# Eight adapter gathers on one queue: ScalarE issues all of layer 1's A rows

### What is the reference?

```
# layer 0
h = einsum(einsum(x, B0[ids0]), A0[ids0])          # rank 16, 8 adapters
x = x + h @ W0.T + b0 + ((h @ A) * p_mix) @ Bmat * 0.5   # p_mix from a softmax gate
# layer 1
h = x @ Wb.T + bb + einsum(einsum(x, A1[ids1]), B1[ids1])  # rank 16, 32 adapters
a_s = max(abs(h), axis=-1) / 127
x = x + (round(h / a_s) @ W8.T) * a_s * weight_scale
```

### What does the change do?

SP no longer issues the gathers for sequences 0 to 3. ACT issues all eight, in order, where it issued 4 to 7: after its copies of the chosen A0 factors and before its wait for B0. SP's wait for the ids moves down to its next use of them, the gathers of B1.

```
--- before.py
+++ after.py
@@ -237,10 +237,6 @@
             load_w0(4)
             load_w0(5)
             sp.dma_start(early_s[:, :], early).then_inc(early_in, 16)
-            sp.wait_ge(ids_in, 16)
-            for b in range(KH):
-                adapter = sp.value_load(ids_s[0:1, NB + b:NB + b + 1], min_val=0, max_val=NA1 - 1)
-                sp.dma_start(rows_of(a1_rows, b), A1[bass.ds(adapter, 1)].rearrange("a r d -> (a r) d")).then_inc(a1_in, 16)
             for row in (2 * RZ, 3 * RZ):
                 sp.dma_start(bb_in[row:row + 1, :], bb.rearrange("(o n) -> o n", o=1)).then_inc(bb_loaded, 16)
             sp.wait_ge(rows_zero, 1)
@@ -257,6 +253,7 @@
             for i in range(2 * KH):
                 half, rows, cols = wb_part(i)
                 sp.dma_start(wb_raw[:, rows, cols], Wb[half, :, rows, :]).then_inc(wb_in[i], 16)
+            sp.wait_ge(ids_in, 16)
             for b in range(NB):
                 adapter = sp.value_load(ids_s[0:1, NB + b:NB + b + 1], min_val=0, max_val=NA1 - 1)
                 sp.dma_start(rows_of(b1_raw, b), B1[bass.ds(adapter, 1)].rearrange("a r d -> (a r) d")).then_inc(b1_in, 16)
@@ -393,7 +390,7 @@
             for b in range(KH, NB):
                 last = nc.scalar.copy(a0_s[:, :, b, :], a0_raw[:, bass.ds(chosen[b - KH], 1), :, :].rearrange("p a k r -> p (a k) r"))
             last.then_inc(a0_picked_act, 1)
-            for b in range(KH, NB):
+            for b in range(NB):
                 adapter = act.value_load(ids_s[0:1, NB + b:NB + b + 1], min_val=0, max_val=NA1 - 1)
                 act.dma_start(rows_of(a1_rows, b), A1[bass.ds(adapter, 1)].rearrange("a r d -> (a r) d")).then_inc(a1_in, 16)
 
```

More of the change, by code:

```diff
@@ L239, in _ @@
             sp.dma_start(early_s[:, :], early).then_inc(early_in, 16)
[L240 to L243, removed]
             for row in (2 * RZ, 3 * RZ):
```

### What does the profiler show before the change?

One profiled execution on the slowest core, in us unless ns is written; L12 is line 12 of the kernel. 1 busy time (PEld: TensorE's weight loads), 2 busy tenths in 40 slices (PEclk: granted clock), 3 DMA queues, 4 the chain that ended last, 5 costly groups with the idle time before them and its releaser, 6 DMA issues.

```text
span 328.1 us, 5298 instructions
## 1 busy us (share of the span) xinstructions
PE 314.9 (96%) x2063; PEld 260.3 (79%) x2063; DVE 145.3 (44%) x323; ACT 75.8 (23%) x160; POOL 91.9 (28%) x84
## 2 busy tenths in 40 slices
PE   6879998999999999999999999999999999999994
PEld 6347677778888888888888878888888888888894
DVE  6131379945351824164325424361527052805064
ACT  2111188323121402131122103130213021401010
POOL 3034000614020631244032603170307030622045
PEclk9979999999999999999999999999999999999998
DMA  7999972192513231623233323233224311131114
GB/s 228 362 343 406 385 251 71 32 338 63 88 32 130 47 104 60 147 56 106 64 100 83 102 87 96 68 78 128 70 93 73 137 32 66 30 92 31 65 34 192
DMA packets 32111, 40.76 MB, mean 124 GB/s; under 512 B 18885, under 2 KB 19141, under 8 KB 31960
## 3 DMA queue, kind: packets, MB, share of 16 engines
q1 hardware_dynamic: 14920, 33.88, 31.3%
q10 hardware_dynamic: 17024, 4.46, 7.7%
q0 software_dynamic: 144, 2.10, 1.7%
HBM read 23.85 MB, written 8.39 MB: 98 GB/s over the span
## 4 chain that ended last, share of the span: by engine, by line
PE 87%; DVE 3%; SPq 3%; DMA 2%; issue 1%; POOL 1%; ACT 1%; POOLq 0%; DVEq 0%
PE pY L959 16%; PE pY L961 16%; PE pY L960 16%; PE acc L1016 15%; DMA a_rows<-in_A_dram 2%; PE pY L970 2%; PE pG L936 2%; PE pY L994 2%; PE pG L937 2%; PE pY L861 1%; PE acc L826 1%; PE pG L826 1%; PE acc L959 1%; PE acc L960 1%; PE acc L961 1%
## 5 line engine op out<-in xcount | busy, mean ns | idle before, releaser
L959 PE MATMUL pY<-wb_hi,x1h 128*128 128x512 f32 x224 | 89.4, 399 | 0.0
L961 PE MATMUL pY<-wb_hi,x1h 128*128 128x512 f32 x224 | 87.5, 391 | 0.0
L960 PE MATMUL pY<-wb_lo,x1h 128*128 128x512 f32 x224 | 87.5, 390 | 0.0
L353 POOL TENSOR_TENSOR x1h<-xr,x1h 128x512 fp32r<-128x512 f32 x30 | 39.6, 1340 | 96.7 <-ACT x1h L451 96.7
L360 POOL TENSOR_TENSOR xr<-scaled,xr 128x512 f32<-128x512 f32 x28 | 35.7, 1286 | 108.3 <-DVE scaled L753 108.3
L730 DVE TENSOR_REDUCE mag<-pY 128x1 f32<-128x512 f32 x30 | 20.6, 689 | 78.5 <-PE pY L994 78.5
L1016 PE MATMUL acc<-a_t,w_t 128*128 128x256 bf16 x448 | 51.3, 273 | 0.0
L961 PEld LDWEIGHTS pY<-wb_hi,x1h 128*128 128x128 f32 x224 | 42.1, 188 | 9.1
L959 PEld LDWEIGHTS pY<-wb_hi,x1h 128*128 128x128 f32 x224 | 42.2, 188 | 8.0
L960 PEld LDWEIGHTS pY<-wb_lo,x1h 128*128 128x128 f32 x224 | 42.2, 188 | 7.7
L1016 PEld LDWEIGHTS acc<-a_t,w_t 128*128 128x128 bf16 x448 | 43.2, 98 | 6.5 <-issue 1.4
(11 more groups left out here) (174 smaller groups left out, 311.8 us busy)
## 6 DMA issues: line engine op xcount, KB each, us to landing
xr<-in_x_dram SPq DMA_DIRECT2D x16, 512.0 KB, 4.2
out_dram<-xr SPq DMA_DIRECT2D x15, 512.0 KB, 3.1
w_t<-in_W_dram SPq DMA_DIRECT2D x8, 512.0 KB, 10.0
wb_raw<-in_Wb_dram SPq DMA_DIRECT2D x8, 512.0 KB, 12.7
xst<-in_x_dram SPq DMA_DIRECT2D x6, 512.0 KB, 11.0
w_t<-in_W_dram POOLq DMA_DIRECT2D x1, 2048.0 KB, 8.8
lora_r<-b SPq DMA_DIRECT2D x24, 64.0 KB, 2.5
r<-ub SPq DMA_DIRECT2D x21, 64.0 KB, 2.4
```

The source lines that it names most:

```text
L353: nc.gpsimd.tensor_tensor(x1h[:, t % 3, ks, 1, :], xr[(t // 2) % 3][:, t % 2, ks, :], x1h[:, t % 3, ks, 0, :].bitcast(F32), ALU.subtract). ...
L959: nc.tensor.matmul(y_bank(t, half)[:, :], hi, wb_hi[:, k, cols], start=(k == 0), stop=False)
L960: nc.tensor.matmul(y_bank(t, half)[:, :], hi, wb_lo[:, k, cols], start=False, stop=False)
L961: nc.tensor.matmul(y_bank(t, half)[:, :], lo, wb_hi[:, k, cols], start=False, stop=False)
```

### What were the times without the change?

| what | value |
|---|---|
| median time | 330.37 us |
| profiled execution, time | 329.89 us |
| profiled execution, span | 328.1 us |
| PE busy | 314.9 us (96%) |
| DVE busy | 145.3 us (44%) |
| ACT busy | 75.8 us (23%) |
| POOL busy | 91.9 us (28%) |
| chain that ended last, by engine | PE 87%, DVE 3%, SPq 3%, DMA 2%, issue 1%, others 3% |
| transfers, mean over the span | 124 GB/s |
| transfers, 10 to 17 us | 335 GB/s, the 16 transfer engines busy throughout |
| TensorE's wait for the A1 rows | 2.4 us, from 16.82 to 19.19 us |

### What was expected?

TensorE, waiting for the last gather of layer 1's A rows, was taken to set the end. The last landing 2.1 us later, added to 330.4 us, gave 332.4 us; likeliest 332.2 us, range 330.2 to 333.7 us.

### What happened to the run time?

Change in run time: +1.2%.

The changed kernel takes 333.17 us (median of 4 runs, 332.72 to 333.49) beside 329.53 us of the kernel before (4 runs, 328.19 to 330.78): a ratio of 1.0117, 95% interval 1.0084 to 1.0149. It is slower by about 1.2%. The profiled execution took 332.72 us, 2.83 us more than that of the kernel before, and its span is 330.9 us beside 328.1 us.

The account below looks back on a forecast made before the run.

Parts of the forecast that it names:

- the sum: Whole kernel: 330.4 us before plus 2.1 us for the later last landing, given as 332.4 us.
- the likeliest case: Whole kernel: the single most likely time, put at 332.2 us.
- What bounds the kernel there: TensorE before the A1 row transposes: idles 2.4 us for the last gather; later landing reaches the end almost whole.
- The landing: Last A1 gather: lands 6.8 us after issue, at 21.3 us, 2.1 us later than before.
- SP's x loads: The x pieces on SP: in flight some 4.5 us sooner, so the transfer engines stay full.
- The way to a faster end: ACT's last gather: without W0 transfers queued ahead it lands in 3.5 us, at 18.0 us; kernel 329.2 us.

### Why was the prediction right, and which term it missed?

**Direction and size.** The prediction was 332.2 us, in a range of 330.2 to 333.7 us; the kernel took 333.17 us, inside the range. It had given "slower by over 1%" 13% and "within 1%" 85%. The measured 1.17% has an interval of 0.84% to 1.49%, on both sides of that bound. The delay was forecast at 2.1 us; the two traces show 2.83 us. Counted from the 330.37 us that the forecast started from, the measured time is 2.80 us more. Two slips of the sum are small: 330.4 and 2.1 make 332.5 and not 332.4, and (9.5 - 5.7) / 3 is 1.27 and not 1.26. That the likeliest case was put at 332.2 us, below the sum, has no reason in it.

**What bounds the kernel there: right.** TensorE waits for the eight gathers of the A rows, 2.4 us before and 4.7 us after the change (TensorE's waits, before and then after: total in us, times, longest):

```profile
PE pG L885 <- DMA a_rows<-in_A_dram: 2.4, 1, 2.4
```

```profile
PE pG L882 <- DMA a_rows<-in_A_dram: 4.7, 1, 4.7
```

Everything behind it is one chain, as the prediction said: the delay is 2.83 us at 26.42 us, where the transposes and the four matmul instructions behind them end, and 2.8 us at the end of the span.

**The main cause: the id reads and issues of eight gathers, one after the other on ACT.** Reading one id into a register and issuing one gather took ACT 1.30 us on average (eight issues from 5.60 to 14.68 us). Before, two engines shared this, and the last issue was at 11.10 us. With the eight gathers on ACT but at constant addresses, so that the reading of the ids is left out, the issues came 0.66 us apart, the last landed at 16.3 us, while TensorE was still at work on the product ahead of the transposes (to 16.8 us), and the kernel took 328.47 us. That is a ratio of 0.9983 to the kernel before, which took 329.86 us in that session, instead of 1.0117: the whole loss is gone, though each gather took as long to land (5.5 to 6.9 us) as in the changed kernel (5.6 to 6.7 us). The prediction put the last issue at 14.5 us; it was at 14.68 us, with one pause of 0.38 us ahead of the seventh that nothing in the profile explains.

The Trainium skill says on its page "DMA: Bandwidth & Descriptors", section "Issuing engines are not separate DMA queues", that transfers issued from several engines share the same 16 transfer engines, and that issuing from more than one saves only the sequencer's time, "which is usually small relative to the DMA itself". The trace agrees on what is saved, but not that it is small here: 9.08 us pass from the first issue to the last of eight gathers, more than the 5.6 to 6.7 us that each gather takes to land.

**The landing: right, in part by luck.** The prediction took 6.8 us from the last issue to landing; it was 6.75 us. So the last landing, forecast at 21.3 us, came at 21.43 us. The 6.8 us were chosen between the 5.1 and 7.7 us of two gathers of before and not worked out, so that they came out to 0.05 us is luck: with 5.1 us the landing would have been forecast 1.7 us earlier, with 7.7 us 0.9 us later. The prediction held that SP's x loads, in flight some 4.5 us sooner, would keep the transfer engines full; they were 5.2 us sooner. They are not what sets the landing: with them held back to their old place the last gather still landed 7.08 us after its issue, and the kernel took 332.68 us, 2.82 us above the 329.86 us of the kernel before in the same session.

**The way to a faster end did not come.** The strongest one that the prediction named was ACT's last gather landing within 3.5 us, as the first load of A0 does, for lack of W0 transfers ahead of it in its queue, and a time of 329.2 us. No gather of the changed kernel landed in under 5.6 us.

**The missed term: the clock behind the wait.** The sum passed the later landing on to the end unchanged. In fact, in the two traces, TensorE comes back from the wait at 1.2 GHz, and stays there longer after the longer wait. The eight transposes of the A rows and the four matmul instructions behind them took 1.97 + 2.44 = 4.41 us before and 1.97 + 2.97 = 4.94 us after: 0.53 us more. With 36 transposes whose results nothing reads put into the wait, the clock stayed at 2.4 GHz, the two groups took 1.10 + 1.72 = 2.82 us, and the kernel 331.70 us, though the rows landed no sooner. So the half clock costs about 1.6 us before the change and 2.1 us after it. 2.29 us of later start and 0.53 us of clock make the 2.83 us within rounding.

The Trainium skill says on its page "TensorE: Matmul & The Clock Gate", section "Part 1: The HAM clock gate", that the halved clock is the default and that activity releases it. The rows at this wait agree: 0.50 on coming back from it, 1.00 throughout where it was filled. A fall of the clock with TensorE busy, as the last section shows one, is not what that sentence tells of.

**What stays open.** The medians differ by 3.64 us, 0.8 us more than the traces; the traced 2.83 us, a ratio of about 1.0086, lies near the lower end of the interval. The granted clocks of the runs point to a reason. Of the 31 runs of the kernel before in the session of the experiments, 18 have a mean clock of 0.989 to 0.994 and a median span of 328.4 us, and 13 have 0.997 or more and 326.6 us, 1.8 us less; the traced one, at 0.992 and 328.1 us, is like the 18. All four runs of the changed kernel lie at 0.988 to 0.990. The 1.8 us are about what the half clock behind the wait costs before the change, 1.6 us by the working above. So in the 13 the clock probably did not fall there, and against such a run the change costs more than 2.83 us. No such run was traced, so this is not shown.

### What carries over to other kernels?

When transfers with addresses read at run time are put on one engine, count that engine's own sequence first: reads and issues, one after the other, to the last issue, and only then the landing. Here each gather cost 1.3 us of sequence, half of it for reading its id, so splitting them four and four over two engines was worth 2.3 us in the landing, while six on ACT and two on SP took the same time as four and four (330.06 us, ratio 1.0000). Ask too what comes next on the path: with constant addresses the transposes and the matmuls behind them ended 4.2 us earlier than before the change, but the last x piece landed only at 31.25 us, and 1.5 us of the gain went there. Add to a longer wait of TensorE what the half clock takes behind it; it was 0.53 us on 2.29 us here.

### What did the runs show of the hardware that was not expected?

The clock fell while the profile has TensorE busy all the time. In the kernel with constant addresses the projections of the x pieces, whose weights are 128x32, ran at half the clock, with no idle time in TensorE's rows from 9.69 us up to them (stretch in us, its length, busy time of TensorE, of its weight loads, of VectorE, ScalarE and GpSimd with their instructions in brackets, then the granted clock as a share of 2.4 GHz, the busy share of the transfer engines, GB/s):

```profile
26.00:27.00 1.00, 1.00 (x11) 1.00 (x10) 0.00 (x0) 0.21 (x2) 1.00 (x1) 1.00 1.03 410
28.00:29.00 1.00, 1.00 (x24) 0.82 (x20) 0.15 (x1) 0.33 (x2) 0.32 (x1) 0.50 1.02 401
29.00:30.00 1.00, 1.00 (x24) 0.69 (x16) 0.00 (x0) 0.27 (x1) 0.00 (x0) 0.50 1.03 418
```

The same projections ran at the full clock in the kernel before and in the changed one (96 in 3.31 us); here the first 80 took 4.00 us, about 1.2 us more than at that rate. It hardly delayed the end, since the last x piece landed only at 31.25 us. What made the clock fall is not shown.

Loads issued sooner did not arrive sooner while the transfer engines were full. In the changed kernel SP issued the six x pieces 5.2 us (the first) to 3.5 us (the last) earlier than before. They landed from 24.1 to 30.5 us, and before from 23.7 to 31.0 us: the median time to landing grew from 11.0 to 16.3 us, and issuing the six took 4.54 us instead of 2.81 us.
